# An adaLN block with linear attention and routed experts: GpSimd waits for each batch of eight row scatters to land

**Profiler page.** One profiled execution on the slowest core, in us unless ns is written; L12 is line 12 of the kernel. 1 busy time (PEld: TensorE's weight loads), 2 busy tenths in 40 slices (PEclk: granted clock), 3 DMA queues, 4 the chain that ended last, 5 costly groups with the idle time before them and its releaser, 6 DMA issues.

```text
span 622.4 us, 14879 instructions
## 1 busy us (share of the span) xinstructions
PE 391.8 (63%) x4314; PEld 345.2 (55%) x4315; DVE 469.1 (75%) x1027; ACT 322.5 (52%) x699; POOL 340.8 (55%) x323
## 2 busy tenths in 40 slices
PE   3554657777438774108999999999999997000000
PEld 3343545656327663006999999999998896000000
DVE  5969999988898886614788888878899987733334
ACT  1243545467608674106888887888887884000000
POOL 4000799500017777777777700005878878877762
PEclk9996777597858886557999999999999999555555
DMA  8989800000001113313444433333544443522222
GB/s 228 379 258 302 254 0 0 0 0 0 1 5 47 55 52 120 116 52 122 129 139 130 139 93 91 95 84 106 140 130 126 127 125 107 164 74 83 67 69 66
DMA packets 98881, 66.52 MB, mean 107 GB/s; under 512 B 8096, under 2 KB 94240, under 8 KB 98592
## 3 DMA queue, kind: packets, MB, share of 16 engines
q1 hardware_dynamic: 90656, 49.32, 27.4%
q0 software_dynamic: 8192, 16.79, 9.0%
HBM read 32.49 MB, written 33.59 MB: 106 GB/s over the span
## 4 chain that ended last, share of the span: by engine, by line
PE 39%; POOL 21%; DVE 16%; issue 13%; DMA 5%; SPq 3%; ACT 2%; DVEq 1%; ACTq 0%; POOLq 0%
PE psA L1028 17%; POOL slot_rows L423 11%; POOL ROW L434 10%; PE psA L1016 9%; PE psH L1016 4%; PE psV L1016 4%; DVE ATT L637 3%; DMA gate_rows<-gate_pair 2%; PE psQK L1006 2%; DMA GA<-gate_rows 2%; PE psX L1006 1%; SPq L303 1%; DVE ATT L684 1%; DVE w_bound L822 1%; DVE stats L715 1%
## 5 line engine op out<-in xcount | busy, mean ns | idle before, releaser
L434 POOL DMA_INDIRECT ROW<-slot_out,POS x128 | 145.4, 1136 | 105.4 <-issue 105.0
L423 POOL DMA_INDIRECT slot_rows<-ROW,POS x128 | 136.1, 1064 | 105.0 <-issue 105.0
L1028 PE MATMUL psA<-WST,ATT 128*128 x1920 | 124.3, 219 | 1.8 <-DVE VP L858 1.5
L1028 PEld LDWEIGHTS psA<-WST,ATT 128*128 128x128 f16 x1920 | 115.3, 98 | 6.8 <-issue 3.1
L849 DVE SCALAR_TENSOR_TENSOR ATT<-ATT,f_scales 128x1024 f16<-128x1024 f32 x80 | 102.7, 1284 | 2.8
L847 DVE TENSOR_SCALAR ATT<-ATT,f_scales 128x1024 f16<-128x1024 f32 x80 | 60.3, 754 | 50.8 <-ACT ATT L558 50.6
L558 ACT ACTIVATE ATT<-psA,b1T,f_scales 128x256 f32<-128x256 f32 x160 | 77.4, 565 | 21.1 <-PE psA L1016 19.3
L1016 PE MATMUL psA<-WT,WST 128*128 128x256 f16 x480 | 60.4, 276 | 1.7 <-ACT WT L551 1.7
L867 DVE TENSOR_TENSOR ROW<-ROW,CW x16 | 19.6, 1222 | 46.7 <-POOL flag L441 46.4
L558 ACT ACTIVATE ATT<-psV,b1T,f_scales 128x256 f32<-128x256 f32 x80 | 40.8, 561 | 20.4 <-PE psH L1016 20.4
L1016 PEld LDWEIGHTS psA<-WT,WST 128*128 x480 | 45.2, 99 | 8.4 <-issue 2.3
(11 more groups left out here) (196 smaller groups left out, 834.6 us busy)
## 6 DMA issues: line engine op xcount, KB each, us to landing
XR<-slot_rows SPq DMA_DIRECT2D x80, 128.0 KB
slot_out<-VP SPq DMA_DIRECT2D x80, 128.0 KB
slot_rows<-zero SPq DMA_DIRECT2D x1, 5632.0 KB, 28.7
slot_rows<-zero SPq DMA_DIRECT2D x1, 4608.0 KB, 38.3
X<-in_x SPq DMA_DIRECT2D x8, 512.0 KB, 6.9
WST<-in_W SPq DMA_DIRECT2D x2, 2048.0 KB, 12.0
GA<-gate_rows SPq DMA_DIRECT2D x2, 2048.0 KB, 10.6
out<-X SPq DMA_DIRECT2D x16, 256.0 KB, 2.4
```

Of the source, the lines that this page charges most:

```text
L423: nc.gpsimd.indirect_dma_start(xg[g], bass.IndirectOffsetOnAxis(ap=POS[:, k * TILES + t:k * TILES + t + 1], axis=0), ROW[:, t * 2 * D:(t + ...
L434: nc.gpsimd.indirect_dma_start(YG[:, o:o + D], None, yg[g], bass.IndirectOffsetOnAxis(ap=POS[:, i:i + 1], axis=0)).then_inc(gathered[c % 2 ...
L1028: last = mm(psD[k % 2][:, h * D:(h + 1) * D], a[:, k % 2, i:i + TOK], W2S[:, ds(e * 2 * FF + b * FF + m * D, D)], start=(m == 0 and c == 0 ...
```

**Starting point.**

| | us |
|---|---|
| median of 3 runs | 625.18 (625.11 to 626.17) |
| profiled execution | 624.16 |
| its span in the trace | 622.4 |
| TensorE matmul busy | 391.8 (63%) |
| VectorE busy | 469.1 (75%) |
| ScalarE busy | 322.5 (52%) |
| GpSimd busy | 340.8 (55%) |
| GpSimd, scatter (L423), 128 instructions | 136.1 busy, 105.0 idle just before them |
| software DMA queue, share of 16 engines' span | 9.0% |

**Reference program.**

```python
mod = (_silu(c) @ wmod).reshape(32, 6, 1, -1)
sa, ca, ga, sb, cb, gb = (mod[:, n] for n in range(6))       # ga, gb kept away from zero
h = _layernorm(x) * (1 + ca) + sa
x = x + ga * attention(h)                                    # causal linear attention, memory term
h = _layernorm(x) * (1 + cb) + sb
gate = softmax(h @ w_gate.T)
topk_scores, topk_idx = top_k(gate, 2)
cw = (one_hot(topk_idx, 8) * topk_scores[..., None]).sum(axis=1)
u = gelu(einsum('td,edh->teh', h, W1) + b1)                  # exact gelu
y = einsum('teh,ehd->ted', u, W2) + b2
x = x + gb * einsum('ted,te->td', y, cw)
```

**Patch.** Ahead of each step of four tiles within a group, GpSimd waits until every transfer that it has issued so far for that group has landed. The wait ahead of a group's first batch is for zero and is left out, so it waits 8 times in group 0 (9 batches) and 6 times in group 1 (7 batches). The transfers, their order and their data stay the same.

```diff
                 pool.wait_ge(pos_ready, g + 1)
                 pool.wait_ge(row_ready, sum(GPAIRS[:g + 1]))
                 for t in range(G0[g], G0[g] + GT[g]):
+                    if (t - G0[g]) % PT == 0:
+                        ge(pool, scattered[g], 16 * 2 * (t - G0[g]))
                     for k in range(2):
                         nc.gpsimd.indirect_dma_start(
                             xg[g], bass.IndirectOffsetOnAxis(ap=POS[:, k * TILES + t:k * TILES + t + 1], axis=0),
                             ROW[:, t * 2 * D:(t + 1) * 2 * D], None).then_inc(scattered[g], 16)
```

**Effect.** New time over old: 1.0163, so slower.

The kernel after takes 634.82 us (median of 8 runs) against 625.15 us (median of 8 runs) before: 9.7 us slower, ratio 1.0163 with a 95% interval of 1.0143 to 1.0182. (The ratios in this document are not those of the medians: they are formed from means, and one run of this kernel at 638.35 us pulls its mean up.) The prediction had the direction, but with 645.6 us, 20.4 us more than before, twice the size. The profiled execution after took 634.43 us, its span is 632.7 us.

The account below looks back on a forecast made before the run. The prediction took GpSimd's issue of group 0's scatter as the bound: 625.2 us plus 8 waits x 2.55 = 20.4 us, with group 1's waits off the path, gave 645.6 us, range 642.5 to 651.0.

Parts of the forecast that it names:

- What bounds the kernel there: Before the expert loop: GpSimd's issue of group 0's scatter bounds the kernel, so added waits delay the loop and everything behind.
- the price of one wait: At each of group 0's 8 added waits: about 2.55 us, all on the path, 20.4 us together.
- 2.23 us of landing: At each group 0 wait: the last transfer's landing costs 2.23 us from where the next instruction would have begun.
- to start GpSimd again: After each wait's landing in group 0: an estimated 0.1 to 0.3 us before GpSimd runs again.
- a slower first instruction: First scatter instruction after each wait: up to 0.35 us longer, as one after a long idle took 1.31, not 0.96.
- No backlog to relieve: Group 0's scatter: the last transfer lands 2.23 us after issue despite 71 before it, so no backlog a wait could relieve.
- strongest way to the other side: At batch borders: transfers land while GpSimd still issues or pauses, waits nearly free, about 625.5 us; chance within 0.2% 0.03.
- Group 1 off the path: Group 1's scatter: 6 waits of 2.5 to 3.5 us, 15 to 21 us, within 38 us of slack, cost nothing.

**Why the prediction had the direction right and the size wrong.**

**What bounds the kernel there: right.** The prediction said that GpSimd's issue of group 0's row scatter sets the start of the expert loop, so that a pause in it delays everything. After the change the first slot load went out 10.4 us later (289.19 us instead of 278.81), the last load 10.4 us later as well, GpSimd's first gather 10.4 us later, and the span grew by 10.3 us.

**The main cause of the 9.7 us.** Eight waits in group 0, each of which stops GpSimd for 1.54 us where it paused 0.30 us before: 8 x 1.24 = 9.9 us. With these eight waits alone the kernel took 634.87 us, against 634.82 us with the whole change and about 625 us without it. With the waits in group 1 alone it took 624.09 us, against 624.94 without any.

**The step that failed: the price of one wait.** The prediction put it at 2.55 us: 2.23 us of landing "from the point where the next instruction would have begun", up to 0.3 us to start GpSimd again, and something for a slower first instruction. The 2.23 us came from a DMA piece in the profile before, in the chain of work that ended last; it starts at 276.56 us. The prediction took the scatter instruction at 275.30 us for the last of group 0. It is the 71st; the 72nd begins at 276.56 us, just where the DMA piece begins, so that piece holds 0.96 us of the instruction's own work, which was there before the change too. From the end of the instruction the landing takes 2.23 - 0.96 = 1.27 us. What a wait really costs is:

```
1.27 us  end of the last instruction to its landing
+0.27    landing to GpSimd's next instruction (1.54 in all)
-0.30    the gap that was there before
 1.24 us for each wait, x 8 = 9.9 us   (predicted 2.55 x 8 = 20.4)
```

The prediction took no gap off, because it counted from where the next instruction would have begun; with the piece read rightly, the count starts at the end of the last instruction, and the gap has to come off. The two together, 0.96 and 0.30 us, are the 1.26 us by which the landing term was too large. The start of 0.27 us was within the prediction's estimate of 0.1 to 0.3, for which it had no row. The slower first instruction did not come: behind the eight borders it took 0.95 or 0.96 us seven times and 1.15 us once. The 1.31 us of the very first one followed an idle time of 66 us, not one of 1.5.

The Trainium skill, "Perfetto Trace Analysis", section "DMA Instruction — SWDGE (GPSIMD)", says that the profile's end of such an instruction is the end of descriptor generation and not of the data movement. The trace agrees: group 0's last transfer lands 1.27 us after its instruction's end. The Trainium skill, "DMA: Bandwidth & Descriptors", section "Anatomy of one DMA — SWDGE (gpsimd) path", gives a fixed cost of about 2.0 us for each such DMA. The 2.22 us from the start of the instruction to the landing is close to that.

**No backlog to relieve: right.** The prediction said that no transfers had gathered that a wait could relieve. With a wait behind every two transfers of group 0 the pause was 1.52 to 1.54 us in 34 of 35 cases, the same as behind eight, so the pause is the last transfer's landing and not a queue that drains. That run had 35 waits and took 671.72 us, 46.8 us more, of which 34 pauses of about 1.53 us account for 42 us, and one of 5.91 us for 5.6; that one fell beside a 2 MB load, and that the load caused it is argued and not tested.

**The landing and not the wait instruction.** A kernel that waited before each batch for the batch before the last one, whose last transfer had landed some 9 us earlier (nine instructions of 1.26 us, less 2.23), had no pause at its borders longer than the usual 0.30 or 0.31 us and took 623.14 us, against 624.94 without any wait. So a wait that is met already costs nothing measurable. The prediction's strongest way to the other side was that each wait finds everything landed and is nearly free: that holds for a wait one batch behind, and not for the batch just issued.

**Group 1 off the path: right, with a price too high.** The prediction expected 15 to 21 us of added waiting against 38 us of slack, the time from the end of group 1's scatter to the first load of its slots. (Its landing at 361.7 us holds the same misreading: it counts the 2.23 us from the instruction's end.) The six waits paused GpSimd 11.6 us after the change (1.59 to 2.54 us each), 9.8 us more than the usual gaps. Group 1's scatter then ended at 382.05 us, and its first load went out at 410.29, 28.2 us later.

**What to carry to other kernels.**

In this kernel a wait for transfers just issued cost the issuing engine the landing of the last one alone, 1.24 us for each wait, with two transfers in a batch as with eight; if ordering or back-pressure is wanted, waiting one batch behind was free here. Before a piece of the chain that ended last is added to a sum, find in the timeline which instruction begins where the piece begins: a DMA piece can hold the issuing instruction's own time. Then take off the gap that was there already.

**What the hardware showed that was not expected.**

- The pause is very steady: 1.53 to 1.54 us for all eight of group 0, with the attention part running beside it or not. Beside the expert loop's traffic it was 1.59 to 2.54 us (1.53 to 2.84 with the waits in group 1 alone), and the one wait beside a 2 MB load was 5.91 us.
- The kernel that waited for landed batches was 1.8 us faster than before (ratio 0.9975, 0.9966 to 0.9985). Its expert loop runs as before; its gathers by GpSimd run 1.4 us or more ahead from the fourth one on, since the first begins 0.43 us earlier and the first three take 3.04 us instead of 4.04. What shortens them is open.
- The kernel with waits in group 1 alone was 0.9 us faster (0.9978 to 0.9997). The spans of the two profiled executions, 622.3 and 622.4 us, do not show it, and its cause is open.
